# Reciprocals of a linear attention sent through DRAM in one transfer and read back in 4 KB pieces, with the steps of five engines reordered

### What is the reference?

```python
# attention, on layernorm(x)
q, k, v, g = x @ Wq, x @ Wk, x @ Wv, x @ Wg + bg     # each split in 16 heads of 64
q = elu(q) + 1.0
k = elu(k) + 1.0
g = sigmoid(g)
kv = einsum('bhnd,bhne->bhde', k, v)
z = 1.0 / clip(einsum('bhnd,bhd->bhn', q, k.sum(axis=-2)), 1e-06)
out = einsum('bhnd,bhde->bhne', q * SCALE, kv) * z[..., None] * g
out = merge_heads(out) @ Wo
x1 = x + layernorm(out)
# channel mix, on x = layernorm(x1)
xr = mu_r * x + (1 - mu_r) * x_prev
xk = mu_k * x + (1 - mu_k) * x_prev
r = sigmoid(xr @ W_r.T)
out = r * (square(relu(xk @ W_k.T)) @ W_v.T)
y = x1 + layernorm(out)
```

### Which lines change?

The mask of the denominators puts the heads of even number in rows 0 to 7 and those of odd number in rows 8 to 15 of a block of 32. The DRAM tensor grows from 16 to 32 rows, and all 128 partitions of the reciprocals go to it in one transfer. Each transfer back takes one run of 1024 floats (4 KB) for all of its 64 partitions. Besides, the order of steps changes on TensorE, ScalarE, VectorE and GpSimd, in all three parts. Of the long diff the hunks on z and the changed orders that matter most are shown.

```diff
@@ -49,7 +49,8 @@
     denmask = np.zeros((P, NC, DW))
     for j in range(NC):
         for s in range(2):
-            denmask[D * s:D * s + D, j, head_of(j, s)] = 1.0
+            h = head_of(j, s)
+            denmask[D * s:D * s + D, j, NC * (h % 2) + h // 2] = 1.0
     last = np.zeros((1, H * KVW))
     last[0] = np.tile([0.0] * D + [1.0] * (KVW - D), H)
     out = np.zeros((P + 1, H * KVW))
...
@@ -115,7 +116,7 @@
 
         den, recip = sb("den", [P, P]), sb("recip", [P, P])
         z = sb("z", [P, NC, T])
-        z_all = nc.dram_tensor("z_all", (H, T), F32).ap()
+        z_all = nc.dram_tensor("z_all", (DW, T), F32).ap()
         calm = sb("calm", [P, T], F32R)
         tail = sb("tail", [P, 8, T])
 
...
@@ -238,14 +239,13 @@
 
 
                 need(sp, recip_ready, b, 1, 1)
-                for t in range(NT):
-                    sp.dma_start(z_all[:, P * t:P * t + P], recip[DW * t:DW * t + H, :]).then_inc(z_out, 16)
-                need(sp, z_out, b, 16 * NT, 16 * NT)
+                sp.dma_start(z_all.rearrange("h (t n) -> t h n", t=NT), recip[:, :]).then_inc(z_out, 16)
+                need(sp, z_out, b, 16, 16)
                 for i in range(QUADS):
                     for s in range(2):
-                        sp.dma_start(z[D * s:D * s + D, 2 * i:2 * i + 2, :],
-                                     z_all.rearrange("(c s) n -> s c n", s=2)[s:s + 1, 2 * i:2 * i + 2, :]
-                                     .to_broadcast([D, 2, T])).then_inc(z_in[i], 16)
+                        sp.dma_start(z[D * s:D * s + D, 2 * i:2 * i + 2, :].rearrange("p c n -> p (c n)"),
+                                     z_all[0:H, :].rearrange("(s c) n -> s (c n)", s=2)[s:s + 1, 2 * T * i:2 * T * (i + 1)]
+                                     .to_broadcast([D, 2 * T])).then_inc(z_in[i], 16)
 
             def body(b, par, two):
                 load_x(b + 1)
...
@@ -546,41 +546,41 @@
                 project_k(0, 0, 3)
                 centre("g", 0)
                 project_k(0, 0, 4)
-                centre("g", 1)
                 project_k(0, 0, 5)
                 project_k(0, 0, 6)
-                project_k(0, 0, 7)
                 add_ktx(0, 0)
+                centre("g", 1)
                 centre("v", 0)
                 add_ktx(0, 1)
+                project_k(0, 0, 7)
+                centre("v", 1)
                 add_ktx(0, 2)
+                project_q(0, 0, 0)
                 add_ktx(0, 3)
-                centre("v", 1)
-                project_q(0, 0, 0)
                 project_q(0, 0, 1)
                 add_ktx(0, 4)
+                project_q(0, 0, 2)
+                transpose_wm()
+                project_q(0, 0, 3)
+                project_q(0, 0, 4)
                 add_ktx(0, 5)
-                project_q(0, 0, 2)
-                project_q(0, 0, 3)
                 add_ktx(0, 6)
-                project_q(0, 0, 4)
                 project_q(0, 0, 5)
-                transpose_wm()
+                project_q(0, 0, 6)
                 add_ktx(0, 7)
-                project_q(0, 0, 6)
                 project_q(0, 0, 7)
                 ktv(0, 0)
                 ktv(0, 1)
                 project_g(0, 0, 0)
                 project_g(0, 0, 1)
-                project_g(0, 0, 2)
-                denominators(0)
 
             def body(b, par, two):
+                denominators(b - 1)
+                project_g(b - 1, 1 - par, 2)
+                transpose_x(b)
                 project_g(b - 1, 1 - par, 3)
                 project_g(b - 1, 1 - par, 4)
                 project_g(b - 1, 1 - par, 5)
-                transpose_x(b)
                 project_g(b - 1, 1 - par, 6)
                 project_g(b - 1, 1 - par, 7)
                 numerators(b - 1, 0, ybank[2:4])
...
@@ -616,33 +616,33 @@
                 project_q(b, par, 4)
                 if two:
                     tail_r(b - 2)
+                project_q(b, par, 5)
                 ktv(b, 0)
                 ktv(b, 1)
                 project_out(b - 1, 2)
                 project_out(b - 1, 3)
                 if two:
                     tail_v(b - 2)
-                project_q(b, par, 5)
+                project_out(b - 1, 4)
                 project_q(b, par, 6)
-                project_out(b - 1, 4)
+                project_q(b, par, 7)
                 project_out(b - 1, 5)
-                project_q(b, par, 7)
-                project_g(b, par, 0)
                 project_out(b - 1, 6)
                 project_out(b - 1, 7)
+                project_g(b, par, 0)
                 project_g(b, par, 1)
-                project_g(b, par, 2)
                 tail_attn(b - 1)
-                denominators(b)
 
             def final():
+                denominators(B - 2)
+                project_g(B - 2, 0, 2)
                 project_g(B - 2, 0, 3)
                 project_g(B - 2, 0, 4)
                 transpose_x(B - 1)
                 project_g(B - 2, 0, 5)
+                numerators(B - 2, 0, ybank[2:4])
                 project_g(B - 2, 0, 6)
                 project_g(B - 2, 0, 7)
-                numerators(B - 2, 0, ybank[2:4])
                 project_k(B - 1, 1, 0)
                 project_k(B - 1, 1, 1)
                 numerators(B - 2, 1, (dbank, sbank), other=True)
...
@@ -691,21 +691,21 @@
                 project_g(B - 1, 1, 2)
                 project_g(B - 1, 1, 3)
                 project_g(B - 1, 1, 4)
+                numerators(B - 1, 0, ybank[2:4])
                 project_g(B - 1, 1, 5)
-                numerators(B - 1, 0, ybank[2:4])
+                project_g(B - 1, 1, 6)
                 numerators(B - 1, 1, abank)
-                project_g(B - 1, 1, 6)
                 project_g(B - 1, 1, 7)
                 tail_x2(B - 2)
                 numerators(B - 1, 2, ybank[2:4])
                 numerators(B - 1, 3, abank)
+                tail_k(B - 2)
                 project_out(B - 1, 0)
-                tail_k(B - 2)
                 project_out(B - 1, 1)
                 project_out(B - 1, 2)
+                project_out(B - 1, 3)
                 tail_r(B - 2)
                 tail_v(B - 2)
-                project_out(B - 1, 3)
                 project_out(B - 1, 4)
                 project_out(B - 1, 5)
                 project_out(B - 1, 6)
...
@@ -1238,7 +1239,7 @@
 
             def reciprocals(b):
                 need(dve, den_out, b, 1, 1)
-                need(dve, z_out, b, 16 * NT, 0)
+                need(dve, z_out, b, 16, 0)
                 dve.reciprocal(recip[:, :], den[:, :]).then_inc(recip_ready, 1)
 
             def gate_numerator(b, c, banks):
...
@@ -1529,14 +1529,14 @@
                 moments_x1(B - 2, 0)
                 gate_numerator(B - 1, 0, ybank[2:4])
                 gate_numerator(B - 1, 1, ybank[2:4])
+                gate_z(B - 1, 0)
+                gate_z(B - 1, 1)
                 gate_numerator(B - 1, 2, abank)
                 gate_numerator(B - 1, 3, abank)
-                gate_z(B - 1, 0)
-                gate_z(B - 1, 1)
                 gate_z(B - 1, 2)
                 gate_z(B - 1, 3)
+                shift_r(B - 2)
                 shift_k(B - 2)
-                shift_r(B - 2)
                 gate_numerator(B - 1, 4, ybank[2:4])
                 gate_z(B - 1, 4)
                 gate_numerator(B - 1, 5, ybank[2:4])
```

More of the change, by code:

```diff
@@ L654, in final @@
                 project_k(B - 1, 1, 5)
+                tail_x2(B - 3)
                 add_ktx(B - 1, 0)
-                tail_x2(B - 3)
-                add_ktx(B - 1, 1)
                 project_k(B - 1, 1, 6)
                 project_k(B - 1, 1, 7)
+                add_ktx(B - 1, 1)
                 add_ktx(B - 1, 2)
                 add_ktx(B - 1, 3)
+                add_ktx(B - 1, 4)
+                tail_k(B - 3)
                 project_q(B - 1, 1, 0)
-                tail_k(B - 3)
                 project_q(B - 1, 1, 1)
+                add_ktx(B - 1, 5)
                 project_out(B - 2, 0)
@@ L678, in final @@
                 project_out(B - 2, 3)
+                add_ktx(B - 1, 7)
                 project_out(B - 2, 4)
@@ L718, in final @@
                 end_k(0)
+                end_r(0)
+                end_r(1)
                 end_k(1)
-                end_r(0)
                 end_v(0)
-                end_r(1)
                 end_v(1)
@@ L926, in first @@
                 round_w("k", 0)
-                round_w("k", 1)
                 split_xt0(1)
                 split_xt0(0)
+                round_w("k", 1)
                 round_w("q", 0)
+                split_x(0)
                 round_w("q", 1)
-                split_x(0)
                 exp_k(0, 0)
@@ L936, in first @@
                 round_k(0, 0)
+                round_k(0, 1)
                 exp_k(0, 3)
-                round_k(0, 1)
+                round_w("g", 0)
                 round_k(0, 2)
                 round_k(0, 3)
-                round_w("g", 0)
                 exp_k(0, 4)
+                round_w("g", 1)
```

(127 more changed lines are left out.)

25 lines of the change are left out of this document (9 added, 16 removed).

### What did one profiled run look like?

How to read it: one execution, slowest core, us unless ns; L and a number is a source line. 1 busy time by engine, 2 the same in 40 slices (tenths; PEclk the granted TensorE clock), 3 DMA queues, 4 the chain that set the end, 5 groups by cost and what they waited for, 6 DMA issues and landing times. The chain is left out here.

```text
span 359.0 us, 7656 instructions
## 1 busy us (share of the span) xinstructions
PE 339.1 (94%) x2271; PEld 243.0 (68%) x2271; DVE 287.4 (80%) x691; ACT 268.8 (75%) x476; POOL 241.8 (67%) x252
## 2 busy tenths in 40 slices
PE   5999999999999999999999999999999989997753
PEld 4776667775888578875788477865788458754533
DVE  5877399769987899869887899779986898579665
ACT  6976786668976898679876898679868897658322
POOL 2481469926976678946976677856975479826833
PEclk9999999999999999999999999999999999999996
DMA  7500190009300580009200670019100750066001
GB/s 259 144 3 1 46 231 22 1 6 222 73 0 3 124 204 0 3 18 229 79 0 0 146 179 0 0 42 238 47 3 4 171 123 4 2 160 136 3 1 58
DMA packets 26752, 26.79 MB, mean 75 GB/s; under 512 B 3553, under 2 KB 18017, under 8 KB 26722
## 3 DMA queue, kind: packets, MB, share of 16 engines
q1 hardware_dynamic: 26048, 26.03, 30.1%
q10 hardware_dynamic: 674, 0.40, 0.4%
HBM read 24.06 MB, written 2.36 MB: 74 GB/s over the span
## 5 line engine op out<-in xcount | busy, mean ns | idle before, releaser
L1632 POOL TENSOR_TENSOR k_lo<-k,k_hi 128x512 fp32r<-128x512 f32 x64 | 88.0, 1399 | 28.1 <-ACT k_hi L801 27.9
L1638 POOL TENSOR_TENSOR o_lo<-gate_out,o_hi 128x512 fp32r<-128x512 f32 x64 | 86.3, 1377 | 13.0 <-ACT o_hi L834 13.0
L809 ACT ACTIVATE e<-bank,minus 128x512 f32<-128x512 f32 x64 | 43.5, 686 | 22.7 <-PE bank L280 21.8
L1253 DVE TENSOR_TENSOR gate_out<-gate_out,z 128x512 f32<-128x512 f32 x64 | 54.5, 888 | 0.5 <-DMA z<-z_all 0.2
L278 PE MATMUL bank<-xt_hi,whi 128*128 128x512 f32 x128 | 53.7, 419 | 0.0
L1215 DVE SCALAR_TENSOR_TENSOR q<-e,bank 128x512 f32<-128x512 f32 x64 | 43.5, 682 | 12.5 <-ACT e L809 11.7
L820 ACT ACTIVATE gate_out<-bank,bias 128x512 f32<-128x512 f32 x64 | 42.1, 689 | 13.9 <-PE bank L280 13.5
L280 PE MATMUL bank<-xt_hi,wlo 128*128 128x512 f32 x128 | 50.7, 396 | 0.0
L279 PE MATMUL bank<-xt_lo,whi 128*128 128x512 f32 x128 | 50.6, 396 | 0.0
L795 ACT ACTIVATE e<-bank,minus 128x512 f32<-128x512 f32 x64 | 42.3, 684 | 8.7 <-PE bank L280 8.5
L1209 DVE SCALAR_TENSOR_TENSOR k<-e,bank 128x512 f32<-128x512 f32 x64 | 42.6, 684 | 3.5 <-ACT e L795 3.0
(11 more groups left out here) (124 smaller groups left out, 688.4 us busy)
## 6 DMA issues: line engine op xcount, KB each, us to landing
z<-z_all SPq DMA_DIRECT2D x64, 256.0 KB, 5.4
x_res<-in_L_attn_x_dram SPq DMA_DIRECT2D x8, 256.0 KB, 7.1
x_in<-in_L_attn_x_dram SPq DMA_DIRECT2D x7, 256.0 KB, 6.9
out_dram<-y_out SPq DMA_DIRECT2D x6, 256.0 KB, 6.9
tail<-in_L_attn_Wk_dram SPq DMA_DIRECT2D x1, 512.0 KB, 4.8
tail<-in_L_attn_Wq_dram SPq DMA_DIRECT2D x1, 512.0 KB, 5.8
tail<-in_L_attn_Wg_dram SPq DMA_DIRECT2D x1, 512.0 KB, 6.6
tail<-in_L_attn_Wv_dram SPq DMA_DIRECT2D x1, 512.0 KB, 7.4
```

What stands on the lines that cost most here:

```text
L809: act.activation(e[:, c % RING, :], ybank[c % 2][:, :], ACT.Exp, bias=minus1[:, 0:1]).then_inc(eq_ready, 1)
L1253: dve.tensor_tensor(o[:, c, :], th[:, c, :], z[:, c, :], ALU.mult).then_inc(o_ready, 1)
L1632: pool.tensor_tensor(k_lo[:, i % RING, :], k[:, i % RING, :], k_hi[:, i % RING, :].bitcast(F32), ALU.subtract).then_inc(klo_ready, 1)
L1638: pool.tensor_tensor(o_lo[:, c % RING, :], o[:, c, :], o_hi[:, c % RING, :].bitcast(F32), ALU.subtract).then_inc(olo_ready, 1)
```

### What were the times without the change?

| what | value |
| --- | --- |
| time, median of 3 runs | 364.27 us (363.2 to 367.45) |
| the profiled execution: its own time | 360.85 us |
| the profiled execution: span | 359.0 us |
| TensorE matmul busy | 339.1 us (94%) |
| VectorE busy | 287.4 us (80%) |
| ScalarE busy | 268.8 us (75%) |
| GpSimd busy | 241.8 us (67%) |
| `gate_z`, 64 steps | 54.5 us, 888 ns each |
| transfers of z back, 64 issues | 5.4 us from issue to landing |
| TensorE's waits, longest in total | 3.8 us at the start for the first constant; 3.3 us for a tile of the last layer norm |

### What was expected?

The prediction took the steady part to be bound by TensorE (busy 40.00 of 40.00 us). Its terms, 1.0 - 0.2 - 0.2 - 1.0 = -0.4 us, gave 363.9 us, between 361.0 and 366.4, no change within the noise.

### Did it help?

New time over old: 1.0074, so slower.

The changed kernel took 366.26 us (median of 20 runs, 365.26 to 367.47) and the kernel before 363.52 us (median of 20, 361.31 to 367.45). The ratio is 1.0074, with a 95% interval of 1.0054 to 1.0094: slower, by 2.7 us. The sum of the forecast was 0.4 us faster. The kernel before spreads over 6 us and the changed one over 2 us, and that spread turned out to be a part of the answer. In a later comparison on one chip before stood at 365.98 us (23 runs) and the changed kernel at 366.61 (12 runs), a ratio of 1.0015, 0.9983 to 1.0047, which is no measurable difference. So the changed kernel keeps its time, and the one it is compared with does not. The ratios leave out three slow executions (369.44 and 370.51 us of before, 367.05 us in experiment 1), which the medians include.

The account below looks back on a forecast made before the run.

Parts of the forecast that it names:

- nothing in the steady part waits for z, so z can't matter there: Steady sequences: TensorE is busy 40.00 of 40.00 us, so an earlier z can't shorten them; only TensorE's step order counts.
- one more switch between kinds of product in five sequences, 0.2 us each, +1.0: Five batches: a projection between the r product and the k^T v products adds one group, 0.2 us each, +1.0 us.
- two neighbouring centring products in the opening, -0.2: First batch: two centring products become neighbours on TensorE, which saves 0.2 us.
- one write brings z 1.3 us sooner; only a wait of 0.20 us stands to gain: Last batch: one write for four starts the transfers back about 1.3 us sooner; VectorE waited 0.20 us, so -0.2 us.
- shorter gaps in the last part, -1.0: Last batch: z steps and the k product come forward, shortening TensorE's gaps (1.61 us before the x2 transposes), estimated -1.0 us.
- The rival: Seven batches: a late bank or ring slot makes TensorE wait about 0.6 us each, 368.0 us; slower by over 1%: 0.11.

Follow-up runs that it names:

- experiment 1: The kernel before with only the new transfers of z and the mask by half, in the old order of steps: 363.44 us (12 runs), ratio to before 0.9934.

### Why was the prediction wrong?

**The main cause.** The new order of steps costs TensorE time, most of it in the last part, and the transfers cost none. With the new transfers and the old order the kernel took 363.44 us. With the new order it took 366.27 us with the old transfers and 366.26 and 366.61 us with the new ones. Putting back the old order of the last part alone, on all engines, brought 364.56 us, so 1.7 to 2.05 us of the loss is there. In the traces, on equal work, the new order takes 2.1 us more up to the second denominators, 40.17 instead of 39.97 us for each steady sequence, and 3.3 us more from the denominators of the last sequence but one to the end, of which about 1 us is a lower granted clock in that execution.

What this comes to against the kernel before depends on that kernel. It often loses time to a z that comes late: its two traced executions took 360.85 and 367.64 us, and a single sequence, with TensorE waiting 2.76 us, is 4.5 us of the difference. Beside a before at 363.52 us the changed kernel is 2.7 us slower; beside one at 365.98 us no difference is measured. No trace of the new order has this long wait, so the order seems to buy steadiness with its cost. That the share of late z sets the median of before is argued from the traces and from the clocks of single executions, not counted in traces.

The measured 366.26 us still lies within the forecast range, whose upper end is 366.4. That is luck and not the mechanism, as the signs of two of its terms, the opening and the last part, were wrong.

**Forecast: nothing in the steady part waits for z, so z can't matter there.** This held for the sequences inside the loop, in all four traces of the old order. It failed for the next one, the first behind the loop, which the forecast counted with them. It was read from one execution, and a fast one: 360.85 us, where 20 runs have a median of 363.52. z lands just before it is needed in that sequence. There, in the old order, a lateness of 0.19 us cost TensorE 1.03 us in one trace, and 1.08 us cost it 2.76 us and a granted clock of 0.64 in another. The lateness grows because a gate step that slips meets GpSimd's subtraction. GpSimd was at work from 248.25 to 249.56 us; the gate step that started near 248.4 was done at 250.10, which is 0.54 us after GpSimd's end, while such a step takes 0.68 us alone. In the trace of the 367.64 us execution the second step was again done 0.54 us after GpSimd's end. The Trainium skill, page "SBUF — State Buffer", section "SBUF: two separate sides", says that VectorE operations with two SBUF inputs and GpSimd operations that read SBUF share a port pair under an exclusive lock, and that the one that comes second blocks for the whole instruction. The trace agrees with that to 0.14 us: the step took 1.7 us, and the 0.54 us of it behind GpSimd's end are a little less than the 0.68 it takes alone.

**Forecast: one more switch between kinds of product in five sequences, 0.2 us each, +1.0.** The size came out in four of the five, the cause is not confirmed. Four steady sequences took 160.70 us instead of 159.87, the fifth only 0.15 us more. But with that projection moved back, and the switch gone, four sequences took 160.79 us and the kernel 366.59. Waits of about 0.1 us stand at other places instead; which step owns them was not found.

**Forecast: two neighbouring centring products in the opening, -0.2.** This failed, by its sign, though no run put the opening back alone. TensorE waited 0.16 and 0.43 us for k and q steps in it, and 0.68 and 0.30 us instead of 0.33 for GpSimd in the second sequence; all six traces of the new order have these waits. The time to the first denominators was 35.8 to 36.8 us in four traces of the old order and 36.5 to 37.8 in six of the new, although the new order has one projection (0.7 us) less ahead of them.

**Forecast: one write brings z 1.3 us sooner; only a wait of 0.20 us stands to gain.** The first half failed. Issuing fell from 1.71 to 0.58 us, but the reads wait for the write to land, and they start 2.75 us behind it instead of 2.78 in the last sequence and 2.5 to 2.6 instead of 2.8 in the steady ones. The second half was right for that execution and too low for others: in the old order the new transfers gave 0.66% (363.44 against 365.92 us, ratio 0.9906 to 0.9962). That late z is what they saved fits the two traces and the clocks: 2 of 12 executions with the new transfers had a mean granted clock of 0.985 or less, as the traced one with the long wait had, and 18 of 35 of before beside them. Still no trace counts it, so it is argued and not shown. In the new order they gave nothing (366.27 against 366.61).

**Forecast: shorter gaps in the last part, -1.0.** This is the step that turned the sign. The forecast took it that bringing z steps and the k product forward would shorten TensorE's waits. Put back, the last part gave 1.7 to 2.05 us, so its new order costs that much instead of saving 1.0. The gap of 1.61 us ahead of the transposes for the channel mix (x2) of the last sequence but one stayed at 1.62 in the first trace and was 1.20 to 1.43 in others, so a little was gained there. Other waits grew. The same transposes one sequence earlier wait 1.47 us where 0.81 was, and the k product 1.17 instead of 0.48, since each was moved ahead of a step of 0.7 us that had filled the time. The v product, which takes the activated k, waits 1.21 instead of 1.00. At the very end the r product stands between the halves of the k product. With the old closing order the way to the end was 19.4 us instead of 19.9 to 21.0 in the traces, and the kernel 0.4 to 0.8 us faster. Which moves make up the rest of the 1.7 to 2.05 us was not taken apart.

**The rival: a moved step makes TensorE wait 0.6 us in each of seven sequences, 368.0 us.** Its direction was right and its place wrong. No steady sequence shows such a wait; the moved steps wait in the opening and in the last part, presumably because less of a neighbouring sequence stands ready there to fill in.

### What carries over to other kernels?

Take the spread of the kernel before as seriously as its median. A profile at the fast end of a 6 us spread shows no wait just because that execution had luck, and what the others wait for is a candidate for gain that the trace doesn't list. Where TensorE is busy for every microsecond, measure from a mark in one sequence to the same mark in the next, since 40.17 and 39.97 us both read as 100%. When the order has changed, check that the same work lies between the marks in both kernels. A step that is moved away from a late input may land beside another engine that it blocks: look at what GpSimd does at the new place before the move.

### What was not expected of the hardware?

- A wait of 1.08 us for a transfer grew to a loss of 4.5 us: 1.8 us more in two gate steps beside GpSimd, and then a stretch behind a TensorE pause of 2.76 us in which the granted clock was 0.64 and matmuls started 0.43 us apart instead of 0.23. Behind a pause of 1.03 us in another trace the clock stayed at 1.00.
- Two gate steps that take 1.29 us together took 3.48 us with GpSimd at work without a gap, 2.7 times as long.
- In the first sequence behind the loop one transfer of the z exchange was slow in all four traces of the old order: an issue of 1.47 us instead of 0.61, one of 1.49, one of 1.03, and in the trace of the 367.64 us execution one of the four writes landed late, so that the reads left after 4.09 us instead of 2.76. Each time the one packet of the instruction queue in that stretch (queue 8) was on its way within 0.8 us of it (at 240.8, 242.8, 264.0 and 239.7 us of its trace). In two traces of the new order that packet came at 238.3 and 239.3 us, ahead of the write of z at 239.0 and 239.7, and the reads left 2.5 and 2.9 us behind the write, where 2.5 and 2.8 are usual. That the packet is the reason is a guess; no run moved it. In the trace with the issue of 1.49 us the read that VectorE waited for had been issued 1.9 us ahead of that issue, so the slow issue is not what made that z late.
